# Layer 1 projection: VectorE places a group's rows first in its round and counts the next group's buckets after that

## What was changed

In VectorE's loop the call of `placed(n)` goes from behind `counted(n + 1)` and `carried(n + 1)` to the front of the round. No instruction is added or taken away, no other engine's stream changes, and all buffers keep their sizes.

```diff
             for n in range(-4, QUADS):
+                if 0 <= n:
+                    placed(n)
                 if 0 <= n + 1 < QUADS:
                     counted(n + 1)
                     carried(n + 1)
-                if 0 <= n:
-                    placed(n)
                 if 0 <= n + 2 < QUADS:
                     scaled(n + 2)
                 if n + 4 < QUADS:
```

## The computation

```python
attn_out = jnp.einsum('ibe,de->ibd', attn_vec, Wo)
...
scores = x @ W_hash.T
buckets = jnp.mod(jnp.floor(scores * BUCKET_SCALE + SALT).astype(jnp.int32) + LAYER_ID, N_EXPERTS)
selected = buckets[:, :K_ACTIVE]                 # K_ACTIVE = 2
flat_e = selected.reshape(-1)
C = int(np.ceil(T * K_ACTIVE / N_EXPERTS * CAPACITY_FACTOR))
oh = jax.nn.one_hot(flat_e, N_EXPERTS, dtype=jnp.int32)
pos = jnp.sum((jnp.cumsum(oh, axis=0) - 1) * oh, axis=1)
valid = pos < C
buf = jnp.zeros((N_EXPERTS, C, D)).at[flat_e, pos_c].add(jnp.where(valid[:, None], x_rep, 0.0))
```

## Baseline

| | us |
|---|---|
| median of 3 runs (lowest, highest) | 2227.18 (2219.77, 2228.05) |
| the profiled execution | 2225.14 |
| its span in the profile | 2223.4 |
| TensorE busy | 1781.8 |
| VectorE busy | 1148.0 |
| ScalarE busy | 853.2 |
| GpSimd busy | 810.8 |

### Profiler output for the unedited kernel

The page is one execution under the profiler, slowest core; times in us unless marked ns, Lnnn a source line. Parts: engine busy times, 40 slices in busy tenths (PEclk is TensorE's granted clock), DMA queues, the critical chain, the costliest instruction groups (busy, mean ns, idle before and its releaser), DMA issues. The chain is left out here.

```text
span 2223.4 us, 49210 instructions
## 1 busy us (share of the span) xinstructions
PE 1781.8 (80%) x14415; PEld 1528.6 (69%) x14415; DVE 1148.0 (52%) x3723; ACT 853.2 (38%) x1736; POOL 810.8 (36%) x872
## 2 busy tenths in 40 slices
PE   5865625999999999999996878888645269999990
PEld 2544415999999999999995445555545147777770
DVE  2477662666665655665664865666565512222214
ACT  2333302444445444445442654555111023333330
POOL 7745573111111111111111332333467724454451
PEclk9988857999999999999997997989655579999995
DMA  4322212121212212121212643222010045454547
GB/s 118 96 69 79 78 61 76 49 59 46 59 47 58 56 50 59 47 60 47 58 41 73 226 175 92 83 78 59 21 40 23 11 125 159 134 136 130 139 138 233
DMA packets 224845, 188.22 MB, mean 85 GB/s; under 512 B 28256, under 2 KB 194189, under 8 KB 222706
## 3 DMA queue, kind: packets, MB, share of 16 engines
q1 hardware_dynamic: 194784, 145.06, 23.0%
q0 software_dynamic: 21248, 32.04, 4.6%
q10 hardware_dynamic: 8594, 8.40, 1.1%
HBM read 110.51 MB, written 85.24 MB: 88 GB/s over the span
## 5 line engine op out<-in xcount | busy, mean ns | idle before, releaser
L1027 POOL DMA_INDIRECT YT<-e_y_t,e_place x152 | 147.5, 970 | 698.4 <-DVE e_y_t L1154 681.6
L1044 PE MATMUL ps<-e_xT,e_w1s 128*128 128x128 f32 x2432 | 322.3, 276 | 0.4 <-ACT e_xT L1103 0.4
L1050 PE MATMUL ps<-e_xT,e_w3s 128*128 128x128 f32 x2432 | 322.0, 276 | 0.0
L1066 PE MATMUL ps<-w,e_g_t 128*128 x2432 | 321.4, 275 | 0.0
L1044 PEld LDWEIGHTS ps<-e_xT,e_w1s 128*128 128x128 f32 x2432 | 296.9, 193 | 0.6 <-ACT e_xT L1103 0.6
L1050 PEld LDWEIGHTS ps<-e_xT,e_w3s 128*128 128x128 f32 x2432 | 296.9, 193 | 0.0
L1066 PEld LDWEIGHTS ps<-w,e_g_t 128*128 128x128 f32 x2432 | 295.8, 192 | 0.2 <-issue 0.2
L1096 ACT ACTIVATE e_gate_t<-ps 128x512 f32<-128x512 f32 x304 | 181.5, 597 | 289.6 <-PE ps L1044 289.6
L1140 DVE TENSOR_TENSOR e_g_t<-e_gate_t,ps 128x512 f32<-128x512 f32 x304 | 209.1, 688 | 103.2 <-PE ps L1050 102.6
L2112 POOL DMA_INDIRECT YT<-i_y_t,i_place x192 | 182.8, 952 | 209.6 <-DVE i_y_t L2160 167.9
L2134 ACT ACTIVATE i_h_t<-ps,i_b_t 128x320 f32<-128x320 f32 x256 | 132.2, 527 | 240.5 <-PE ps L2174 239.5
(11 more groups left out here) (269 smaller groups left out, 2619.9 us busy)
## 6 DMA issues: line engine op xcount, KB each, us to landing
i_w<-in_L_ffn_W SPq DMA_DIRECT2D x128, 256.0 KB
f_bd<-BD SPq DMA_DIRECT2D x128, 128.0 KB, 2.6
BD<-d_pos SPq DMA_DIRECT2D x15, 1024.0 KB, 3.8
XS<-filler SPq DMA_DIRECT2D x38, 325.0 KB, 4.3
w<-in_L_ffn_W SPq DMA_DIRECT2D x48, 256.0 KB
e_x<-XS SPq DMA_DIRECT2D x152, 70.0 KB
YT<-filler SPq DMA_DIRECT2D x38, 256.0 KB, 4.1
i_x<-XS SPq DMA_DIRECT2D x64, 130.0 KB
```

What stands on the lines that cost most here:

```text
L1027: nc.gpsimd.indirect_dma_start(out=YT0, out_offset=bass.IndirectOffsetOnAxis(ap=place[:, n % RING:n % RING + 1], axis=0), in_=y[:, n % RIN ...
L1044: last = nc.tensor.matmul(p1[p][:, bass.ts(c, P)], w1s[:, p, bass.ts(c, P)], xT[:, m % 2, :], start=True, stop=True)
L1050: last = nc.tensor.matmul(p3[p][:, bass.ts(c, P)], w3s[:, p, bass.ts(c, P)], xT[:, m % 2, :], start=True, stop=True)
L1066: last = nc.tensor.matmul(py[p][:, 0:D], g[:, p, c, :], w2[:, bass.ds(e, 1), c, :].rearrange("p o d -> p (o d)"), start=(c == 0), stop=(c ...
```

## Forecast, written ahead of the run

VectorE's round was taken to bound the projection stage before the change, GpSimd's 11.2 us round after it. 21.1 + 7.3 = 28.4 us off 2227.2 us gave about 2199 us, likeliest 2198 us, range 2190 to 2207 us.

## On the chip

Faster: a run takes 1.2% less time than it did.

The kernel after the change took 2198.24 us (median of 4 runs, 2190.37 to 2206.72), the kernel before 2223.83 us (4 runs, 2219.77 to 2228.05). The ratio is 0.9884, with a 95% interval of 0.9843 to 0.9925: 25.6 us less, and by the interval 17 to 35 us less. The profiled execution took 2202.84 us, with a span of 2201.0 us.

A forecast was written before the change was run, and what follows sets the result against it.

The forecast's parts named there:

- The change of limit: Projection stage: VectorE's round falls from 12.66 to 9.9 us, below GpSimd's 11.2 us, so GpSimd becomes the limit.
- the steady term: Projection stage: GpSimd's waits for slots vanish, all but the first, 30.3 - 9.2 = 21.1 us gained.
- The start: Group 0 of the projection stage: placed before group 1's scores are awaited and counted, its first scatter comes 7.3 us earlier.
- the earlier start and the saved waits both count in full: End of the projection stage: it ends with the last scatter, so 21.1 + 7.3 = 28.4 us is gained.
- VectorE's new round: VectorE's loop in the projection stage: 12.66 - 2.75 = 9.9 us, with 1.1 us of the wait for scores left.
- The rival: Busier VectorE slows GpSimd's 128 scatters by 0.24 us each, costing 31 us, kernel 2229 us; chance of slower 0.02.

## Review

### Why the prediction was right, and where its sum was off

**The cause.** VectorE's round, 12.9 us on average (12.66 us in the one that the prediction read), held a wait of 3.6 to 4.7 us for the bucket scores of TensorE; the placing, 2.75 us, needs nothing of those scores, and ahead of the counting it runs inside that wait. The round fell to 10.2 us, below the 11.2 to 11.5 us that GpSimd needs per group for eight scatters and a power. GpSimd's waits for slots fell from 30.3 us in 14 waits to 2.3 us in one, and the stage, from its first power to its last scatter, from 219.4 to 193.6 us. Those 25.8 us are, within the noise, the 25.6 us between the medians, 2223.83 and 2198.24 us.

**The change of limit** was predicted and is shown from both sides. Twelve extra powers on GpSimd cost nothing in the old order (195.2 us from first to last scatter against 195.6) and 10.4 us in the new one (186.9 against 176.5). Two extra products per group on VectorE made its round 0.99 us longer in the new order and the scatters' stretch only 1.7 us, where 10.9 us would have come of it had VectorE set the pace.

**The size of the steady term** was too large. The prediction took all of GpSimd's waits but the first as gain, 21.1 us; from first to last scatter 19.1 us were gained. The step that was mis-sized is "10.15 us of scatters and issue gaps plus one power of 1.06 us", taken to be the same after the change. The issue gaps grew from 35.7 to 37.3 us: behind 12 powers a gap of 0.19 us and between scatters two of 0.30 us came to light that the waits had covered, while one wait of 1.54 us that the profile of before put down to "issue" shrank to the usual 0.30. The scatters took 0.7 us more, 127.4 against 126.7. 21.1 - 1.6 - 0.7 = 18.8 us, which leaves 0.3 us of the 19.1 to the rounding of the rows.

**The start** was predicted as 7.3 us, as the wait for the scores and the counting no longer stand ahead of group 0's slots. Measured from the first power, the first scatter came 6.7 us earlier. The 7.3 us were read from a round in the middle of the stage, in which the wait was 3.83 us and two conversions took 0.24 and 0.42 us; in group 0's own place, from 1577.82 to 1584.63 us, the same stretch is 6.8 us, with a wait of 3.66 us and conversions of 0.17. With both terms the sum was 28.4 us, and 25.8 us came. It went off a median of 2227.2 us, which a fourth run made 2223.8. That this and the oversized sum offset each other is luck, and the predicted 2198 us fell closer to the 2198.24 us than its terms deserve.

**That the earlier start and the saved waits both count in full**, as the stage ends with the last scatter, is true only because every group's order changed. With group 0 alone placed first the first scatter came 7.0 us earlier and the last one 3.2 us: the old round ate the rest, as GpSimd waited 5.21 us for the second group's slots. With all groups but the first placed first, the stretch from first to last scatter was 176.7 us, as in the full change, and the last scatter came 6.8 us later behind the first power than in it (200.4 against 193.6 us): there the whole lead counts. A lead at the start is worth its whole length only where the engine that gets it is the one that sets the pace from there on.

**VectorE's new round** was put at 9.9 us with 1.1 us of its wait left, from a round of 12.66 us; the average before was 12.9 us, and it is 10.2 us now with 1.4 to 1.8 us left. The miss cost nothing, because 10.2 us is below GpSimd's round as 9.9 is.

**The rival** of slower scatters beside a busier VectorE, 0.24 us each for 31 us in all, did not come for all 128: their mean went from 990 to 995 ns, 0.7 us in all. A few do grow by just that much. Scatters that began 0.06 to 0.09 us behind the start of the comparisons by which VectorE marks a group's buckets took 1.18 to 1.22 us instead of 0.97; before the change there were three of them, after it eight. Five more at 0.23 us each would be 1.2 us (an estimate from these rows), which covers the 0.7 us.

### What to carry to other kernels

In an engine's stream, look for a wait and ask which work behind it needs nothing of what is waited for; the order of calls is free to change, and what is moved ahead costs nothing up to the length of the wait. Before adding up the gain, work out the round of the engine that comes next, with the gaps behind each kind of instruction: the gain ends there, and here that was 11.2 to 11.5 us against 12.9. A head start for a starved engine is in large part taken back in the next round, here 3.8 of 7.0 us, unless the engine that feeds it is made faster too.

### What the runs showed of the hardware

**GpSimd's gaps.** Two powers in a row start 1.03 us apart (1721.13 and 1722.16 us in the run with extra powers), with no gap; from a power to a scatter there are 0.19 us of gap, between scatters 0.30 us. Time by start to start gave the right price, 0.97 us per extra power, where duration and a gap gave 1.25. The Trainium skill, Perfetto Trace Analysis, section "GPSIMD Engine Instruction", advises to time such instructions by the spacing of their starts and not by the reported duration; this trace agrees.

**Two engines at the same memory.** In the run with two extra products, whose inputs both lie in the on-chip memory SBUF, a power of GpSimd that began together with them took 1.58 us instead of 1.05:

```profile
1715.81 1.29 DVE L1998 TENSOR_TENSOR g_extra<-h_count_t,h_hot 128x512 f32<-128x512 bf16 x2
...
1715.82 1.58 POOL L1859 TENSOR_TENSOR g_rstd<-g_ve,g_power 128x4 f32<-128x4 f32 x1
```

Powers of 1.34 us began within 0.03 us of the two comparisons by which VectorE marks a group's buckets, which also read both inputs from SBUF, in this run at 1704.27 us and in the run with extra powers at 1598.41 us. Scatters grow too, when they begin just behind the start of these comparisons. In the kernel after the change:

```profile
1657.84 0.76 DVE L1954 TENSOR_TENSOR h_hot<-h_bucket,h_expert 128x256 bf16<-128x256 f32 x2
1657.90 1.22 POOL L1866 DMA_INDIRECT XS<-g_rows,h_slot  x1 [0.30 <-issue]
```

All eight scatters of the kernel after that began 0.06 to 0.09 us behind their start took 1.18 to 1.22 us, and all three of the kernel before 1.20 or 1.21 us. In the run with two extra products a scatter that began inside the pair took up to 1.33 us. Scatters that began before the comparisons or at their end kept their length:

```profile
1713.56 0.97 POOL L1867 DMA_INDIRECT XS<-g_rows,h_slot  x1 [0.30 <-issue]
...
1714.09 0.76 DVE L1955 TENSOR_TENSOR h_hot<-h_bucket,h_expert 128x256 bf16<-128x256 f32 x2
...
1714.84 0.97 POOL L1867 DMA_INDIRECT XS<-g_rows,h_slot  x1 [0.30 <-issue]
```

So did the seven scatters of the kernels before and after that began inside the placing's product of 0.68 us, which has one input in SBUF and one in PSUM, where TensorE leaves its results: all took 0.97 us. The Trainium skill, SBUF — State Buffer, section "Who interferes with whom", has an instruction of VectorE with two inputs in SBUF contend with the reads of GpSimd; the rows of the powers agree with it. The same section infers that such an instruction leaves the making of descriptors alone. By these rows the scatter as a whole is not left alone, 1.20 us instead of 0.97; whether its reading of the slots or its making of descriptors was held is not shown. No run here kept the two engines apart on purpose, so this is a reading of rows that agree across runs and not a test.

**Slack that takes up work.** One extra product of 0.68 us per group on VectorE did not lengthen its round (10.23 us against 10.17). The score matmuls took 0.95 us in these rounds, and 1.11 to 1.41 us in the kernel after from the fourth group on; the granted clock of TensorE was 0.67 on average in every 20 us from 1600 to 1700 us in both runs, so part of the time at its lower level of 1.2 GHz and part at 2.4 GHz. With two extra products it was 0.59 in three of these five stretches, and in three rounds the score matmuls took 1.71 us. That the score matmuls fell into a better part with one product there is a guess from these rows; it was not tried by itself.
